# Eight experts on their routed tokens alone: rows scattered to slot tiles, weights picked by a register, outputs gathered back

## The chip, the cores and the metric

The kernel runs on the 8 cores of one Trainium2 chip, each with 16 of the 128 graphs (64 nodes each, so 1,024 rows of 128 features per core). The cores exchange nothing. The metric is the device time of the slowest core, in microseconds (us). Before the change it is 365.48 us (median of 3 runs, 365.23 to 366.31).

## The reference, cut to what matters

```python
x = x + _L0_gnn_ref(_layernorm(x), adj, ...)      # graph attention
x = x + _L0_ffn_ref(_layernorm(x), ...)           # mixture of experts: this change
x = x + _L1_gnn_ref(_layernorm(x), adj, ...)      # graph attention
x = x + _L1_ffn_ref(_layernorm(x), ...)           # slices and a scan

def _L0_ffn_ref(x, Wr, W1s, b1s, W2s, b2s, W1p, b1p, W2p, b2p):
    B, S, D, F, E, K = (8, 1024, 128, 512, 8, 2)
    shared = gelu(x @ W1s + b1s) @ W2s + b2s
    rw = softmax(x @ Wr)
    topw, topi = top_k(rw, K)
    topw = topw / sum(topw)
    mask = sum(one_hot(topi, E) * topw[..., None], axis=-2)
    h = gelu(einsum('bsd,edf->bsef', x, W1p) + b1p)
    priv = einsum('bsef,efd->bsed', h, W2p) + b2p
    return shared + einsum('bsed,bse->bsd', priv, mask)
```

The mask is zero for six of the eight experts of a row. The last layer begins with two products whose biases matter here: `x @ W_fx.T + b_fx`, and a slice logit made of `(x @ W_x.T + b_x) @ W_slice.T + b_slice`, divided by a temperature.

## The kernel before, in words

A core holds its rows `X` as 8 tiles of 128 rows, in two groups of 4 tiles (512 rows); a prime marks the second group. Every engine has its own order of named stages, written out by hand: `FIRST_ORDER` for the first block (`first_layers`: first attention A3 to A13, router A14 to A17 and R, experts H, S, L, Y, T, and the second attention C0 to C12 of group 0), `LAST_ORDER` for the second block (`slices_phase`, and C0' to C12'). Between the blocks all engines meet at a barrier. Inside a block engines wait on semaphores alone, and each runs its stages strictly in order.

The experts are dense. For each of 9 units per group (unit 0 is the shared expert) TensorE runs H: 4 chunks of hidden features, each three matmuls of 512 columns (every number is split in a high and a low bf16 half: hi·hi, hi·lo, lo·hi; lines 523 to 525). ScalarE takes the gelu out of PSUM (line 651), VectorE casts the high half (S, line 752), VectorE makes one chunk and GpSimd three chunks of the low half (L on VectorE, S on GpSimd, line 350). TensorE's Y then runs 4 row tiles x 4 chunks x 3 matmuls of 128 columns (lines 539 to 541), and VectorE's T adds the result times the mask to X (line 773). W casts each expert's weights to its halves as they land in `w_stage`. `Hot` is a run of matmuls on zeros that keeps TensorE busy. The bias of the experts is a matmul with the transposed mask (A18, A19, M2).

In the second block, Fa opens each of the two products of a tile with a matmul of 3 rows that puts the bias into PSUM (lines 1087 and 1097), ahead of three matmuls of 512 columns (lines 1078 to 1080).

Of the kernel before, what the change touches and what calls it, by code (L numbers as in the profile page):

```python
# [11 lines left out]

# [65 lines left out]
R_STEPS = 18  # L78
# [1754 lines left out]
```

## Time and profile before

| | |
|---|---|
| median of 3 runs | 365.48 us |
| the profiled execution | 367.28 us |
| its span on the slowest core (core 7), first to last instruction | 365.6 us |
| spans of the 8 cores | 357.8 to 365.6 us |
| first block, to the barrier | 0 to 186.7 us |
| second block | 186.7 to 365.6 us |

A profile shows one execution. Busy time counts an engine as busy while any instruction of it runs, and matmuls overlap each other: a matmul that the trace shows as 220 ns long may start 55 ns after the one ahead of it, and this spacing, not the length, is what it costs. Instructions that only set registers, branch or wait are not shown.

### The profile page before, as it was taken

To read this page: it belongs to the slowest core of one execution; us is meant where nothing else is said; L and a number is where in the kernel's file an instruction comes from. 1 tells how busy PE (TensorE), PEld (TensorE's weight loads), DVE (VectorE), ACT (ScalarE), POOL (GpSimd) and SP (SyncE) were. 2 spreads that over 40 slices of the span, in tenths; PEclk is the share of its full clock that TensorE was granted. 3 is DMA by queue.
4 is the path that set the end of the run, shared out by engine and by line. 5 is a ranking of instruction groups with operands and counts; after the bars stand their busy time and mean duration, and the time that the engine had idled before them with its cause. 6 is when DMAs were issued, how large, how long until landed. Compare 5 with 4: busy or idle time off the path is not lost. (4 is left out here: it accounts for less than half of the span.)

```text
span 365.6 us, 7500 instructions; the slowest of 8 cores (357.8 to 365.6 us)
## 1 busy us (share of the span) xinstructions
PE 318.4 (87%) x2937; PEld 203.6 (56%) x2937; DVE 284.8 (78%) x587; ACT 170.1 (47%) x296; POOL 165.4 (45%) x127
## 2 busy tenths in 40 slices
PE   7698969976697779699679859999999999999996
PEld 3454446672684475677634633456755546575664
DVE  5467899998899989699789876798487996749720
ACT  1213745853375428564032834478434656222341
POOL 4434367899363786669513210330407121806210
PEclk9695889989699969899688995999999999899999
DMA  5866305000200000400000000000000000000000
GB/s 132 226 158 183 68 2 181 2 2 1 67 3 0 2 0 3 123 2 3 0 2 1 2 3 0 16 0 5 4 3 2 14 2 14 3 23 3 7 8 15
DMA packets 8475, 11.73 MB, mean 32 GB/s; under 512 B 3757, under 2 KB 5303, under 8 KB 8440
## 3 DMA queue, kind: packets, MB, share of 16 engines
q1 hardware_dynamic: 8440, 11.26, 11.6%
q8 instruction: 23, 0.38, 0.5%
q14 instruction: 12, 0.10, 0.1%
HBM read 10.36 MB, written 0.52 MB: 30 GB/s over the span
## 5 line engine op out<-in xcount | busy, mean ns | idle before, releaser
L350 POOL TENSOR_TENSOR g_lo<-g,g_hi 128x1536 bf16<-128x1536 f32 x18 | 59.7, 3320 | 36.0 <-DVE g_hi L752 35.9
L539 PE MATMUL bank<-w_hi,g_hi 128*128 128x128 bf16 x288 | 58.5, 240 | 13.4 <-DVE X L773 5.7
L540 PE MATMUL bank<-w_lo,g_hi 128*128 128x128 bf16 x288 | 58.5, 240 | 0.0
L541 PE MATMUL bank<-w_hi,g_lo 128*128 128x128 bf16 x288 | 58.5, 241 | 0.0
L651 ACT ACTIVATE g<-bank,b 128x512 f32<-128x512 f32 x72 | 44.7, 689 | 29.5 <-DVE g_lo L350 17.0
L539 PEld LDWEIGHTS bank<-w_hi,g_hi 128*128 128x128 bf16 x288 | 31.5, 109 | 15.2 <-issue 14.7
L1444 POOL TENSOR_TENSOR swbd<-em_d,rden_d 64x512 f32<-64x512 f32 x8 | 12.4, 1544 | 44.1 <-DVE rden_d L1491 42.8
L752 DVE CAST g_hi<-g 128x2048 bf16<-128x2048 f32 x18 | 28.5, 1588 | 4.7 <-PE bank L541 3.4
L540 PEld LDWEIGHTS bank<-w_lo,g_hi 128*128 128x128 bf16 x288 | 31.5, 109 | 0.4
L523 PE MATMUL bank<-h2hi,w_hi 128*128 128x512 bf16 x72 | 29.1, 404 | 2.8 <-POOL w_lo L436 2.2
L541 PEld LDWEIGHTS bank<-w_hi,g_lo 128*128 128x128 bf16 x288 | 31.5, 109 | 0.0
L1453 POOL TENSOR_TENSOR xd<-xtok,fd 128x512 f32<-128x512 f32 x8 | 10.0, 1249 | 42.1 <-DVE attT_c L1621 42.1
L524 PE MATMUL bank<-h2lo,w_hi 128*128 128x512 bf16 x72 | 28.8, 401 | 0.0
L525 PE MATMUL bank<-h2hi,w_lo 128*128 128x512 bf16 x72 | 28.6, 398 | 0.0
L436 POOL TENSOR_TENSOR w_lo<-w_stage,w_hi 128x1024 bf16<-128x1024 f32 x9 | 20.4, 2269 | 15.3 <-DVE w_hi L890 15.2
L1436 POOL TENSOR_TENSOR delta<-diag,dtm 128x512 f32<-128x512 f32 x16 | 18.1, 1152 | 6.2 <-DVE dtm L1554 5.6
L773 DVE SCALAR_TENSOR_TENSOR X<-bank,mask,X 128x128 f32<-128x128 f32 x64 | 17.9, 340 | 3.6 <-PE bank L541 3.3
L350 DVE TENSOR_TENSOR g_lo<-g,g_hi 128x512 bf16<-128x512 f32 x18 | 18.5, 1025 | 0.5
L160 DVE TENSOR_SCALAR xh_a<-X,mv_a,rstd_a 128x128 f32<-128x128 f32 x16 | 13.9, 926 | 3.5 <-POOL rstd_a L428 2.1
L1078 PE MATMUL bank<-UT_hi,inw_hi 128*128 128x512 bf16 x40 | 15.7, 393 | 0.0
L1079 PE MATMUL bank<-UT_lo,inw_hi 128*128 128x512 bf16 x40 | 15.7, 392 | 0.0
L1080 PE MATMUL bank<-UT_hi,inw_lo 128*128 128x512 bf16 x40 | 15.6, 391 | 0.0
(298 smaller groups left out, 793.7 us busy)
## 6 DMA issues: line engine op xcount, KB each, us to landing
w_stage<-in_experts SPq DMA_DIRECT2D x9, 512.0 KB, 4.6
inw_stage<-in_in_wT SPq DMA_DIRECT2D x4, 584.0 KB, 4.7
wo_stage<-in_hy_outT SPq DMA_DIRECT2D x4, 256.0 KB, 3.8
X<-in_x SPq DMA_DIRECT2D x2, 256.0 KB, 3.7
out_x<-X SPq DMA_DIRECT2D x8, 64.0 KB, 1.6
adj_a<-in_adj SPq DMA_DIRECT2D x1, 256.0 KB, 4.0
g<-in_W_x SPq DMA_DIRECT2D x1, 256.0 KB
wfx<-in_W_fxT SPq DMA_DIRECT2D x1, 256.0 KB, 5.0
```

Of the source, the lines that this page charges most:

```text
L350: return eng.tensor_tensor(m.g_lo[e % 3][:, chunks, :], m.g32[(E9 * g + e) % 2][:, chunks, :], m.g_hi[e % 3][:, chunks, :], ALU.subtract)
L436: pool.tensor_tensor(m.w_lo[:, e, :], m.w_stage[e % 2][:], m.w_hi[:, e, :], ALU.subtract).then_inc(k_.w_lo, 1)
L523: pe.matmul(psH[k][:], m.w_hi[:, e, f], m.h2hi[:, at], start=True, stop=False)
L524: pe.matmul(psH[k][:], m.w_hi[:, e, f], m.h2lo[:, at], start=False, stop=False)
L525: pe.matmul(psH[k][:], m.w_lo[:, e, f], m.h2hi[:, at], start=False, stop=True).then_inc(c.hidden_ps, 1)
L539: pe.matmul(out, m.g_hi[e % 3][:, k, tok(t)], m.w_hi[:, e, d], start=(k == 0), stop=False)
L540: pe.matmul(out, m.g_hi[e % 3][:, k, tok(t)], m.w_lo[:, e, d], start=False, stop=False)
L541: last = pe.matmul(out, m.g_lo[e % 3][:, k, tok(t)], m.w_hi[:, e, d], start=False, stop=(k == FFC - 1))
L651: act.activation(m.g32[(E9 * g + e) % 2][:, k, :], psH[k][:], ACT.Gelu, bias=m.b1[:, e * FFC + k:e * FFC + k + 1]).then_inc(c.gelu, 1)
L752: dve.tensor_copy(m.g_hi[e % 3][:], m.g32[(E9 * g + e) % 2][:]).then_inc(p.hi, 1)
L773: last = dve.scalar_tensor_tensor(x1, psY[(E9 * g + e) % 2][:, tok(t)].rearrange("p (t o) -> p t o", t=1), m.mask4[:, t, e - 1:e], x1, ALU ...
L1436: last = pool.tensor_tensor(by_head(m.delta[t % 2][d][:]), diag, spread(m.dtm[g % 2][:, t, d * HEADS:(d + 1) * HEADS]), ALU.mult)
```

## The change: what it does

- **Routing.** The router also keeps which expert each of a row's two choices is (`hits`) and its weight (`gate`). D counts the choices per expert with triangular matmuls and gives each (row, choice) a slot: each expert's slots begin at a multiple of 128, so 512 rows x 2 choices take at most 8 + 7 = 15 slot tiles of 128. E gives the expert of each slot tile (`table`).
- **Scatter.** N lays the normalised rows out as 256 bf16 numbers (high and low half, with a 1 in the place of the last feature, which carries the folded bias). I on GpSimd writes them with 8 indirect DMAs per group to a table `slots` in DRAM, which SP reads back in 4 batches (I), and TensorE transposes (V).
- **Experts.** H and Y keep their form for the shared expert (turns 0 to 3). For a slot tile, H and Y each load the expert's number from `table` into a TensorE register and address the weights through it: 12 matmuls of 128 columns for H, 13 for Y (one adds the bias). H of tile k stands three tiles ahead of Y of tile k-3.
- **Gather.** ScalarE copies 4 tiles of outputs, SP writes them to DRAM (Y), GpSimd gathers them with 8 indirect DMAs per group (G), and VectorE adds them times `gate` to X (G, 8+8 steps).
- **Work per turn.** S and L work on 128x512 now; GpSimd and VectorE take every other low half. F subtracts the folded weight row from each expert's first weights by a matmul with `fold`. The biases of the last layer are folded into `weff` and `wfx`, and the two bias matmuls per tile go.

```diff
+R_STEPS = 17
+D_STEPS = 9
+SLOT_TILES = 2 * GW // P + EXPERTS - 1
+BATCHES = -(-SLOT_TILES // TPG)
+ROW = 2 * D
+RING_G, RING_32, RING_H = 8, 4, 3
+
+
+def turn(g, k):
+
+    return FFC * g + k if k < FFC else FFC * GROUPS + SLOT_TILES * g + k - FFC
+
+
+TURNS = (FFC + SLOT_TILES) * GROUPS
+
+
+def batch_tiles(b):
+    return range(TPG * b, min(TPG * b + TPG, SLOT_TILES))
+
+
+def last_turn(g, b):
+    return turn(g, FFC + batch_tiles(b)[-1])
+
+
...
+    "gpsimd": """K0 P1-0 P1-1 P1-2 P1-3 A1 P1-4 P1-5 W-0 W-1 B-0 W-2 W-3 P0-0 B-1 A12 W-4 W-5 L-0 A1' L-2 W-6 W-7 W-8 I A12'
+        L-0' L-2' P0-1 I' L-4 L-6 L-8 L-10 L-12 L-14 L-16 L-18 L-5' P4-0 G L-7' L-9' C1 L-11' P5-0 L-13' P5-1
+        L-15' C10 P5-2 L-17' P5-3 P6-0 P6-1 P6-2 P6-3 G' Z0""",
...
+            def I(g, b):
+
+                sp.wait_ge(h_.sent, 16 * 2 * TPG * (g + 1))
+                after(sp, h_.T_ps, BATCHES * (g - 1) + b + 1)
+                j0, j1 = batch_tiles(b)[0], batch_tiles(b)[-1] + 1
+                load(m.hx[:, j0:j1, :], dram.slots.rearrange("(j p) c -> p j c", p=P)[:, j0:j1, :], hx_in[b])
+
+            def Y(g, b):
+
+                n = BATCHES * g + b
+                sp.wait_ge(d.y_sb, n + 1)
+                j0, j1 = batch_tiles(b)[0], batch_tiles(b)[-1] + 1
+                load(dram.expert_out[g].rearrange("(j p) c -> p j c", p=P)[:, j0:j1, :],
+                     m.ysb[n % 2][:, 0:j1 - j0, :], ys_out[n % 2])
 
             def P0(_g, _k):
...
+            def I(g):
+                pool.wait_ge(h_.rows, g + 1)
+                pool.wait_ge(d.indexed, g + 1)
+                if g == 0:
+                    pool.wait_ge(h_.cleared, 16)
+                for b in range(BATCHES):
+                    after(pool, hx_in[b], 16 * g)
+                for k in range(2):
+                    for t in range(TPG):
+                        pool.indirect_dma_start(out=dram.slots, out_offset=bass.IndirectOffsetOnAxis(ap=m.place[g][:, k, t:t + 1], axis=0),
+                                                in_=m.row[:, t, :], in_offset=None).then_inc(h_.sent, 16)
+
+            def G(g):
+                for sem in ys_out:
+                    pool.wait_ge(sem, 16 * 2 * (g + 1))
+                after(pool, d.combined, g)
+                for k in range(2):
+                    for t in range(TPG):
+                        pool.indirect_dma_start(out=m.got[:, k, t, :], out_offset=None, in_=dram.expert_out[g],
+                                                in_offset=bass.IndirectOffsetOnAxis(ap=m.place[g][:, k, t:t + 1], axis=0)
+                                                ).then_inc(h_.got, 16)
+
+            def B(_g, k):
...
+            def expert_of(g, j):
+                return pe.value_load(m.table[g][0:1, j:j + 1], min_val=0, max_val=EXPERTS)
+
+            def H(g, k):
+                n = turn(g, k)
+                out = psH[n % RING_H]
+                after(pe, c.gelu, n - RING_H + 1)
+                if k < FFC:
...
+                j = k - FFC
+                if j == 0:
+                    pe.wait_ge(h_.table, g + 1)
+                    pe.wait_ge(k_.w_lo, E9)
+                    pe.wait_ge(k_.w1_lo, EXPERTS)
+                    pe.wait_ge(k_.rows, 16 * 5)
+                pe.wait_ge(h_.T, BATCHES * g + j // TPG + 1)
+                base = expert_of(g, j) * (2 * FF)
+                for i in range(FFC):
+                    f, part = bass.ds(base + i * P, P), out[:, i * P:(i + 1) * P]
+                    pe.matmul(part, w_hi[:, f], m.hxT[:, j, 0, :], start=True, stop=False)
+                    pe.matmul(part, w_hi[:, f], m.hxT[:, j, 1, :], start=False, stop=False)
+                    last = pe.matmul(part, w_lo[:, f], m.hxT[:, j, 0, :], start=False, stop=True)
+                last.then_inc(c.hidden_ps, 1)
...
+                j = k - FFC
+                batch = GROUPS + BATCHES * g + j // TPG
+                if j % TPG == 0:
+                    bank_free(batch)
+                out, r = psY[batch % 2][:, tok(j % TPG)], n % RING_G
+                expert = expert_of(g, j)
+                base = expert * (2 * FF)
+                pe.matmul(out, m.ones3[:], m.b2t[:, bass.ds(expert * D, D)], start=True, stop=False)
+                for i in range(FFC):
+                    f = bass.ds(base + (FF + i * P), P)
+                    pe.matmul(out, m.g_hi[r][:, i * P:(i + 1) * P], w_hi[:, f], start=False, stop=False)
+                    pe.matmul(out, m.g_lo[r][:, i * P:(i + 1) * P], w_hi[:, f], start=False, stop=False)
+                    last = pe.matmul(out, m.g_hi[r][:, i * P:(i + 1) * P], w_lo[:, f], start=False, stop=(i == FFC - 1))
+                last.then_inc(c.spent, 1)
...
+            def G(g):
+                dve.wait_ge(h_.got, 16 * 2 * TPG * (g + 1))
+                dve.wait_ge(d.indexed, g + 1)
+                dve.wait_ge(d.shared, g + 1)
+                for k in range(2):
+                    for t in range(TPG):
+                        x1 = X[:, TPG * g + t:TPG * g + t + 1, :]
+                        last = dve.scalar_tensor_tensor(x1, m.got[:, k, t:t + 1, :], m.gate[g][:, k, t:t + 1], x1, ALU.mult, ALU.add)
+                    last.then_inc((h_.half, d.combined)[k], 1)
+                    if k == 0:
...
 
                 pe.wait_ge(v.xlo, g + 1)
                 after(pe, s.em, T)
-                pe.matmul(b_lg[:], m.ones3[:], m.bias3[:, 0:DI], start=True, stop=False)
-                three(b_lg[:], m.h3hi[:, tok(T)], m.h3lo[:, tok(T)], m.weff_hi[:], m.weff_lo[:], False,
+                three(b_lg[:], m.h3hi[:, tok(T)], m.h3lo[:, tok(T)], m.weff_hi[:], m.weff_lo[:], True,
                       True).then_inc(s.lg_ps, 1)
 
                 if t == 0:
@@ -1094,8 +1327,7 @@
                     pe.wait_ge(s.fx, T)
                 else:
                     pe.wait_ge(s.UT_lo, T - 2)
-                pe.matmul(b_fx[:], m.ones3[:], m.bias3[:, DI:2 * DI], start=True, stop=False)
-                three(b_fx[:], m.h3hi[:, tok(T)], m.h3lo[:, tok(T)], m.wfx_hi[:], m.wfx_lo[:], False,
+                three(b_fx[:], m.h3hi[:, tok(T)], m.h3lo[:, tok(T)], m.wfx_hi[:], m.wfx_lo[:], True,
                       True).then_inc(s.fx_ps, 1)
 
```

The order of the stages is moved on every engine. Three places matter below.

TensorE, from the dense experts of before: the end of a hidden chunk (lines 523 to 525), the mask's bias matmuls (line 555), then the first output matmuls (lines 539 to 541).

```order
L523 MATMUL bank<-h2hi,w_hi 128x512
L524 MATMUL bank<-h2lo,w_hi 128x512
L525 MATMUL bank<-h2hi,w_lo 128x512
L555 MATMUL bank<-b,maskT 128x128 x4
L539 MATMUL bank<-w_hi,g_hi 128x128
L540 MATMUL bank<-w_lo,g_hi 128x128
L541 MATMUL bank<-w_hi,g_lo 128x128
```

TensorE now, the start of the first slot tile's Y: the register load from `table`, register arithmetic (ISA and REGISTER_ALU), the bias matmul, and the first of four pieces of three matmuls.

```order
L638 TENSOR_LOAD table
L638 ISA x2
L701 ISA
L701 MATMUL bank<-b2t,ones 128x128
L704 ISA
L704 MATMUL bank<-w_hi,g_hi 128x128
L705 MATMUL bank<-w_hi,g_lo 128x128
L706 REGISTER_ALU
L706 MATMUL bank<-w_lo,g_hi 128x128
```

A slot tile's output has 11 register instructions and one load from memory beside its 13 matmuls; its hidden half has 10 and one beside 12.

GpSimd before, around the second group's second rstd (line 432); `g_lo` is the low half of a unit.

```order
L350 TENSOR_TENSOR g_lo<-g,g_hi 128x1536 [waits bp_hi,be_y_ps,dw_built]
L436 TENSOR_TENSOR w_lo<-w_stage,w_hi 128x1024 [waits k_w_hi]
L432 TENSOR_TENSOR rstd_a<-veps_a,minus_half 128x4 [waits a_veps2]
L491 TENSOR_TENSOR inw_lo<-inw_stage,inw_hi 128x1168 [waits dw_inw_hi]
L350 TENSOR_TENSOR g_lo<-g,g_hi 128x1536 [waits bp_hi,be_y_ps] x5
```

GpSimd now, the same rstd (line 533) and what stands around it: the last weights, the scatter of group 0 (line 509), and that of group 1.

```order
L538 TENSOR_TENSOR w_lo<-w_stage,w_hi 128x512 [waits k_w_hi]
L509 DMA slots<-row,place 1920x256 [waits hx_cleared,be_indexed,hx_rows]
L509 DMA slots<-row,place 1920x256 x7
L533 TENSOR_TENSOR rstd_a<-veps_a,minus_half 128x4 [waits a_veps2]
L389 TENSOR_TENSOR g_lo<-g,g_hi 128x512 [waits bp_hi] x2
L607 TENSOR_TENSOR wfx<-wfx,wfx_end 128x512 [waits dw_large_in]
L509 DMA slots<-row,place 1920x256 [waits hx_in1,hx_in2,hx_in0,hx_in3,be_indexed,hx_rows]
L509 DMA slots<-row,place 1920x256 x7
```

The rstd that group 1's router needs now stands behind eight indirect DMAs, which stand behind the weights of all experts.

VectorE before, the end of the first block (line 353 ends it) and the first rows of the second.

```order
L330 TENSOR_TENSOR h3lo<-bank,h3hi 128x512 [waits g_xhi]
L353 UNCONDITIONAL_BRANCH
L1472 UNCONDITIONAL_BRANCH [waits barrier_Pool_Activation_PE_DVE_SP_release]
L144 BN_STATS stats_c<-X 128x6 [waits be_added]
L144 BN_STATS stats_c<-X 128x6 x3
```

VectorE now, the same place.

```order
L363 TENSOR_TENSOR h3lo<-bank,h3hi 127x512 [waits g_xhi]
L1180 TENSOR_SCALAR neg_a<-neg_a 128x16 [waits dw_a_exp]
L964 SCALAR_TENSOR_TENSOR X<-got,gate,X 128x128 [waits be_shared,be_indexed,hx_got]
L964 SCALAR_TENSOR_TENSOR X<-got,gate,X 128x128 x3
L964 SCALAR_TENSOR_TENSOR X<-got,gate,X 128x128 [waits hx_half]
L964 SCALAR_TENSOR_TENSOR X<-got,gate,X 128x128 x3
L395 UNCONDITIONAL_BRANCH
L1704 UNCONDITIONAL_BRANCH [waits barrier_Pool_Activation_PE_DVE_SP_release]
```

The wait for group 1's gather (`hx_got`) stands ahead of the barrier, on the engine that the barrier waits for.

## Rows read from the trace of the kernel before

**Rows 1.** The page: engines' busy time, and the clock granted to TensorE in 40 slices.

```profile
PE 318.4 (87%) x2937; PEld 203.6 (56%) x2937; DVE 284.8 (78%) x587; ACT 170.1 (47%) x296; POOL 165.4 (45%) x127
PEclk9695889989699969899688995999999999899999
```

**Rows 2.** Busy time by stretch: expert stage to the barrier, then the second block.

```profile
34.00:186.70 152.70, 124.43 (x1214) 91.26 (x1213) 136.14 (x231) 79.38 (x132) 100.61 (x47) 0.88 0.11 32
186.70:365.60 178.90, 167.66 (x1572) 97.93 (x1572) 128.57 (x295) 84.33 (x147) 49.23 (x56) 0.94 0.03 6
```

**Rows 3.** Costliest groups: line, engine, operation, count, busy us, mean ns, idle before.

```profile
L350 POOL TENSOR_TENSOR g_lo<-g,g_hi 128x1536 bf16<-128x1536 f32 x18 | 59.7, 3320 | 36.0 <-DVE g_hi L752 35.9
L539 PE MATMUL bank<-w_hi,g_hi 128*128 128x128 bf16 x288 | 58.5, 240 | 13.4 <-DVE X L773 5.7
L752 DVE CAST g_hi<-g 128x2048 bf16<-128x2048 f32 x18 | 28.5, 1588 | 4.7 <-PE bank L541 3.4
L523 PE MATMUL bank<-h2hi,w_hi 128*128 128x512 bf16 x72 | 29.1, 404 | 2.8 <-POOL w_lo L436 2.2
L773 DVE SCALAR_TENSOR_TENSOR X<-bank,mask,X 128x128 f32<-128x128 f32 x64 | 17.9, 340 | 3.6 <-PE bank L541 3.3
```

**Rows 4.** Timeline of TensorE near 60 us: start, length (us), line, operation.

```profile
59.87 0.22 PE L541 MATMUL bank<-w_hi,g_lo 128*128 128x128 bf16 x1
59.92 0.22 PE L539 MATMUL bank<-w_hi,g_hi 128*128 128x128 bf16 x1
...
61.42 0.38 PE L524 MATMUL bank<-h2lo,w_hi 128*128 128x512 bf16 x1
...
61.63 0.38 PE L525 MATMUL bank<-h2hi,w_lo 128*128 128x512 bf16 x1
```

**Rows 5.** The chain that ended last: a narrow piece of 16 weight loads and matmuls.

```profile
270.10 0.57 PE bank L1210 x16
```

**Rows 6.** Timeline of SP's queue: issues of DMAs.

```profile
14.63 0.58 SPq L357 DMA_DIRECT2D b_x<-in_b_x  x1
56.23 0.33 SPq L357 DMA_DIRECT2D w_stage<-in_experts  x1
```

**Rows 7.** Timeline of GpSimd and VectorE, router of group 0, first and last step.

```profile
26.11 1.02 POOL L432 TENSOR_TENSOR rstd_a<-veps_a,minus_half 128x4 f32<-128x4 f32 x1 [4.74 <-DVE veps_a L154]
38.47 0.19 DVE L885 TENSOR_TENSOR mask<-mask,key 128x32 f32<-128x32 f32 x1
```

**Rows 8.** Timeline of the engines: single operations of 128x512, and of statistics.

```profile
96.68 0.43 DVE L834 CAST h2hi<-hT_a 128x512 bf16<-128x512 f32 x1 [1.23 <-ACT hT_a L698]
97.14 0.69 DVE L836 TENSOR_TENSOR h2lo<-hT_a,h2hi 128x512 bf16<-128x512 f32 x1
81.72 0.87 DVE L144 BATCH_NORM_STATS2 stats_a<-X 128x6 f32<-128x128 f32 x4
61.93 0.56 ACT L673 COPY wh_a<-bank 128x512 f32<-128x512 f32 x1
```

**Rows 9.** The page, DMA issues: KB each, median us from issue to landing.

```profile
w_stage<-in_experts SPq DMA_DIRECT2D x9, 512.0 KB, 4.6
CS<-xs SPq DMA_DIRECT2D x2, 128.0 KB, 2.3
R<-dAT SPq DMA_DIRECT2D x12, 8.0 KB, 1.9
```

**Rows 10.** Timeline at the barrier: last experts' work and first instructions behind it.

```profile
184.38 0.22 PE L541 MATMUL bank<-w_hi,g_lo 128*128 128x128 bf16 x1
...
184.64 1.13 DVE L773 SCALAR_TENSOR_TENSOR X<-bank,mask,X 128x128 f32<-128x128 f32 x4 [0.65 <-PE bank L541]
...
186.72 0.37 PE L1087 MATMUL bank<-bias,ones 3*128 3x512 bf16 x1 [1.68 <-PEq L353]
```

**Rows 11.** Groups of the bias matmuls of the second block.

```profile
L1097 PE MATMUL bank<-bias,ones 3*128 3x512 bf16 x8 | 3.8, 473 | 0.0
L1087 PE MATMUL bank<-bias,ones 3*128 3x512 bf16 x8 | 3.7, 462 | 2.4 <-PEq L353 1.7 <-DVE em_d L1482 0.7
```

More of the change, by code:

```diff
@@ L368, in K1 @@
                 load(m.b1[:], dram.b1, q.products)
-                load(m.b2[:], dram.b2, q.products)
                 load(m.W1[:], dram.L1_gnn_W, q.products)
+                load(m.bias9, dram.bias, k_.bias_in)
             def K2(_g):
@@ L545, in A18 @@
[L545 to L556 removed]
+            w_hi, w_lo = (table[:].rearrange("p e f -> p (e f)") for table in (m.w_hi, m.w_lo))
@@ new lines, in D_ @@
+            def D_(g):
+                pe.wait_ge(h_.m01, g + 1)
+                pe.wait_ge(k_.preset, 1)
+                after(pe, d.indexed, g)
+                pe.matmul(bC[:, 0:TPG * EXPERTS], m.lower[:], m.m01[:].rearrange("p t e -> p (t e)"), start=True, stop=False)
+                for t in range(TPG - 1):
+                    pe.matmul(bC[:, (t + 1) * EXPERTS:TPG * EXPERTS], m.ones_bf[:],
+                              m.m01[:, t:t + 1, :].to_broadcast([P, TPG - 1 - t, EXPERTS]), start=False, stop=(t == TPG - 2))
+                for t in range(TPG):
+                    last = pe.matmul(bC[:, TPG * EXPERTS:(TPG + 1) * EXPERTS], m.ones_bf[:], m.m01[:, t, :], start=(t == 0),
+                                     stop=(t == TPG - 1))
+                last.then_inc(h_.counted, 1)
@@ new lines, in V @@
+            def V(g, b):
+                n = BATCHES * g + b
+                pe.wait_ge(hx_in[b], 16 * (g + 1))
+                pe.wait_ge(w.built, POOL_BUILDS)
+                if n == 0:
+                    pe.wait_ge(k_.w1_lo, EXPERTS)
+                after(pe, h_.T, n)
+                for j in batch_tiles(b):
+                    for half in range(2):
+                        at = (2 * (j % TPG) + half) * P
+                        last = pe.transpose(psX[:].bitcast(BF16)[:, at:at + P], m.hx[:, j, half * D:(half + 1) * D], m.ident_bf[:])
+                last.then_inc(h_.T_ps, 1)
@@ L611, in Hot @@
                 for _ in range(n):
-                    pe.matmul(psH[FFC - 1][:], m.zeros[:, 0:P], m.zeros[:], start=True, stop=True)
+                    pe.matmul(bC[:], m.zeros[:, 0:P], m.zeros[:], start=True, stop=True)
             def K1(_g):
@@ new lines, in D_ @@
+            def D_(g):
+                then = placer(g, 0)
+                totals = bC[:, TPG * EXPERTS:(TPG + 1) * EXPERTS].rearrange("p (e n) -> p e n", n=1)
+                before = bC[:, 0:TPG * EXPERTS].rearrange("p (t e) -> p t e", e=EXPERTS)
+                dve.wait_ge(h_.counted, g + 1)
+                then(dve.tensor_tensor(m.over[:], totals.to_broadcast([P, EXPERTS, TPG]),
+                                       m.steps[:].rearrange("p (e n) -> p e n", e=1).to_broadcast([P, EXPERTS, TPG]), ALU.is_gt))
+                then(dve.tensor_reduce(m.tiles[:], m.over[:], AX_X, ALU.add))
+                then(dve.tensor_tensor_scan(m.ends[:], m.ones[:, 0:EXPERTS], m.tiles[:], 0.0, ALU.mult, ALU.add))
+                then(dve.tensor_tensor(m.starts[:], m.ends[:], m.tiles[:], ALU.subtract))
+                then(dve.scalar_tensor_tensor(m.at[:], m.starts[:].rearrange("p (t e) -> p t e", t=1).to_broadcast(T3), float(P),
+                                              before, ALU.mult, ALU.add))
+                then(dve.tensor_tensor(m.hits[:], m.hits[:], m.at[:].rearrange("p (k t) e -> p k t e", k=1).to_broadcast(
+                    [P, 2, TPG, EXPERTS]), ALU.mult))
+                then(dve.tensor_reduce(m.slot[:], m.hits[:], AX_X, ALU.add))
+                dve.tensor_copy(m.place[g][:], m.slot[:]).then_inc(d.indexed, 1)
```

480 lines of the change are left out of this document (281 added, 199 removed).

## The prediction

> **What bounds the kernel now.** I read the page first, for shares and the granted clock: TensorE busy 87%, VectorE 78%, and a granted clock of nine tenths of 2.4 GHz or more in most slices, with dips [rows 1]. Then the busy time by stretch. From 34 us to the barrier at 186.7 the experts run: VectorE is busy 136 of 152.7 us, TensorE 124, GpSimd 101; behind the barrier TensorE is busy 168 of 179 us [rows 2]. So the expert stage has no single owner: VectorE and TensorE hand work to each other, and both are nearly full. Then the groups. The work to be removed is the output matmuls (line 539 and its two sisters), the hidden ones (line 523 and two), the casts, the low halves and T [rows 3]. Last the timeline, for what a matmul really costs: at the full clock one of 128 columns starts 0.055 us behind the other, one of 512 columns 0.215 us [rows 4]. A unit is 48 of the first and 12 of the second, 2.64 + 2.58 = 5.2 us, so the 18 units are 94 us of TensorE in a stage of 153 us.
>
> **What goes.** Eight dense units per group become 15 slot tiles of 12 + 13 matmuls of 128 columns: 25 x 0.055 = 1.38 us each. On the array 16 x 5.2 = 83.5 us become 30 x 1.38 = 41 us. VectorE's casts fall from 18 x 2048 columns (28.5 us) to 38 x 512, about 38 x 0.43 = 16 us [rows 3, 8], and T's 64 steps (17.9 us) to 32 of the gather plus two adds. GpSimd's low halves fall from 18 x 1536 (59.7 us) to 19 x 512 [rows 3]. If the array were the limit, the change would win about 40 us. The question is what stands in front of the array.
>
> **A slot tile on TensorE.** What sets its pace is the queue that issues. A narrow matmul with its weight load shows the pace of plain issue: 16 pairs in 0.57 us, 0.018 us an instruction [rows 5]. A slot tile issues 25 pairs (50 x 0.018 = 0.90 us), 21 register instructions and 2 loads from memory into a register. No row shows either of the last two. The load: below, 0.018 us as any instruction; above, SP's slowest issue of a DMA, 0.58 us. I take 0.43, inside SP's issues of 0.33 to 0.58 us [rows 6], because this too is an instruction that the queue works through by itself and that goes out to memory. A register instruction: below 0.018 us, above 0.33 us; I take 0.06, close to the lower end, since it touches no memory. So p = 0.90 + 2 x 0.43 + 21 x 0.06 = 3.0 us per slot tile. The ends are 1.38 us (all at 0.018: then the array is the limit) and 9 us (0.90 + 1.16 + 6.9). I let the array's 1.38 us run under the queue's 3.0 us. The Trainium skill (DMA: Bandwidth & Descriptors, Latency and other measured facts) gives a register load from memory a floor of about 0.6 us; no row here shows one, and with it p would be 3.3 us and the total some 9 us more. The same skill (Advanced Engine Details and Errata, Engine Queue Depths) has TensorE's queue 64 deep, which speaks for letting the two overlap; without overlap a tile would be about 0.5 us longer and the total 13 us more.
>
> **An indirect DMA on GpSimd.** None is in the trace. Below: SP's issue, 0.33 us [rows 6]. Above: GpSimd's 128x1536 low half, 3.3 us [rows 3]. I take 1.1 us, next to GpSimd's rstd of 128x4, 1.02 us [rows 7], since the row addresses too are work over 128 partitions that hardly grows with size. Eight are 8.8 us on GpSimd, and landing takes about 2 us more [rows 9].
>
> **When the first slot tile starts.** Group 0's router ends at 38.7 us now [rows 7]. Ahead of it VectorE gets five F (0.69 each) and N (1.1): 43. D and E are 11 small steps, about 0.22 us apart: 45.5. GpSimd's scatter stands behind the weights W-8 of the last expert, and that behind VectorE's S-0 to S-3, A0' to A5', F-6 to F-8 and TensorE's shared Y (52 x 0.055 = 2.9 us): some 8 us of VectorE, 3 of TensorE and the attention's scores. I put the scatter's start at 65. It ends at 74, and only then comes the rstd of group 1 (1.0 us). From that rstd's end to the mask took 38.7 - 27.1 = 11.5 us for group 0 [rows 7], so group 1's routing ends near 86.5. TensorE's order puts D' ahead of H-4, so the first slot tile starts at 87. That gives back the start that dense experts had at 34.
>
> **From there to the barrier.** V-1, Y-3' and the other transposes: 2.9 + 2.5 us. Up to Y-18 stand 15 tiles and three hidden halves of group 1: 16.5 p = 49.5. Then a round trip: ScalarE copies 0.6, SP writes 2.6, GpSimd issues 8.8, landing 2, VectorE adds 16 x 0.28 = 4.5 (from T [rows 10]), C0 and C1 with their rstd 2.5, and S-8' to L-9' on VectorE and GpSimd and C2 make 4 more: 25 us until C3, which stands in TensorE's order between Y-7' and H-11'. In these 25 us TensorE has 4 tiles (12 us) to do, so 13 us are idle. Behind C3: 8 hidden and 11 output halves, 9.5 p = 28.5, and 3.5 us of C stages. Then the tail, fully exposed, because the barrier waits for it: copy and write of Y-3' 3.2, the last weights of P6 on ScalarE and GpSimd ahead of G' 2.5, eight gathers 8.8, landing 2, VectorE 4.5, less the 1.13 us of T and the rest that stood there before (the last matmul to the barrier is 2.3 us in either [rows 10]): 20 us.
>
> Sum: 87 + 5.4 + 49.5 + 25 + 28.5 + 3.5 + 20 = 219 against 186.7: **32 us later at the barrier**.
>
> **Behind the barrier** 16 bias matmuls of 3 x 512 go. They are 3.8 + 3.7 us of TensorE [rows 11], which is busy 94% there, so I count 7 us as gained. Everything else is as before. Cover: the extra POOL presets, F, B and the 1 MB of zeros written to `slots` lie beside the first attention; where they aren't hidden they are in the 4.5 us I gave F and N, with 3 us more at the upper end.
>
> The profiled execution, 365.6 us of span and 367.28 in all, becomes 390.6 and 392.3; it stands 1.8 us above the median, so the median becomes 365.5 + 25 = **390**.
>
> **The rivals.**
> - *Register work is cheap (faster, 0.27).* If loads and register instructions issue at about 0.02 us, or go ahead while the array works, p is 1.5. The barrier comes at 87 + 5.4 + 24.8 + 25 + 14.3 + 3.5 + 20 = 180, and less 7 us the total is 352. For it: plain instructions do issue at 0.018 us [rows 5]. Against: the two loads need an answer from memory before the next address exists. The point of decision is p: with 26 p + 141 - 186.7 - 7 = 0 it is faster below p = 2.0 us.
> - *The same tile, but cheap scatters (0.10, slower still).* At 0.43 us per indirect DMA, 24 of them on the path (I, G, G') save 16 us: 374. Only with p under 2.65 does that pair end faster; those cases are in the first rival.
> - *Register addresses are dear (0.20).* If a matmul with a register address also costs 0.04 us more and a register instruction 0.1 us, p = 0.90 + 0.86 + 2.1 + 1.0 = 4.9, and the total is 390 + 26 x 1.9 = 439. Speaks for it: nothing in the trace was issued with such an address, so 0.018 is not measured for it.
> - *Gain and loss cancel (within 0.3%, 0.03).* p = 2.0 with my latencies: 365.
> - *The dense experts were hidden anyway.* VectorE is busy 136 of 153 us [rows 2]; if it were the only limit, what comes off it would give 12 us of casts and 8 of T back. That is in the sum as the reason why I charge VectorE nothing in the slot tiles: per tile 0.43 + 0.35 us there and 0.69 us of gelu on ScalarE lie under 3 us.
>
> **How the numbers follow.** Forecast 390 with its own range 372 to 415: 0.40; dear addresses 0.20; cheap scatters 0.10; cheap registers 0.27; cancel 0.03. The predicted time is that of the likeliest. For 8 in 10 the range goes to 350, which takes in the cheap-register case, and to 435, which leaves out the far half of the dear one. Faster by over 0.3% (about what this kernel's runs can tell from no change) 0.27, within it 0.03, slower 0.70.
>
> **What would show it.** (1) TensorE's matmuls of a slot tile come in bursts with gaps that end on nothing the profile shows ("issue" or TensorE's own queue), and a tile's 25 matmuls take about 3 us from first to first; under 1.6 us would prove the first rival. (2) The first slot tile starts at 87 us, give or take 8. (3) GpSimd's 8 scatters are about 1.1 us apart and stand ahead of group 1's second rstd. (4) TensorE stands idle some 13 us ahead of C3, on VectorE's x-hat of group 0. (5) About 20 us pass between the last expert matmul and the barrier, against 2.3. (6) The second block is 7 us shorter. The forecast is wrong most likely in p, which is counted 26 times; then in the start at 87, where the attention of group 1 no longer competes with dense experts for VectorE and GpSimd and may run faster than I let it.

## The result and the profile after

The change makes the kernel slower: **449.77 us** median (449.25 to 451.45, 4 runs) against 365.6 us for the kernel before (365.23 to 366.31, 4 runs), ratio 1.231 with a 95% interval of 1.227 to 1.235. The direction was forecast, the size was not: 390 us, range 350 to 435.

The page of the slowest core of the kernel after, span 448.5 us, answers to [rows 1]:

```profile
PE 315.0 (70%) x2755; PEld 205.0 (46%) x2755; DVE 233.7 (52%) x590; ACT 158.4 (35%) x283; POOL 151.9 (34%) x173
PEclk8866865966668786766965555998999999999999
```

VectorE, ScalarE and GpSimd have less to do than before, TensorE about the same, and all of them stand still more. The barrier is now at 275.9 us. Busy time of the same two stretches as [rows 2], with the same columns:

```profile
34.00:275.90 241.90, 139.33 (x1124) 99.44 (x1122) 90.49 (x240) 66.29 (x117) 84.34 (x72) 0.68 0.18 54
275.90:448.50 172.60, 157.66 (x1556) 96.09 (x1556) 127.74 (x295) 84.26 (x147) 49.26 (x56) 0.97 0.03 7
```

The expert stage grew from 152.7 to 241.9 us while VectorE's work in it fell from 136 to 90 us; the second block shrank from 178.9 to 172.6 us. Everything lost lies ahead of the barrier, in three places.

**The front.** First the SyncE queue, then TensorE (what it idled for in brackets), both of the kernel after:

```profile
17.24 1.44 SPq L399 DMA_DIRECT2D w_stage<-in_experts  x2
43.79 0.76 SPq L399 DMA_DIRECT2D w_hi<-hxT  x1
...
52.66 0.84 SPq L399 DMA_DIRECT2D inw_stage<-in_experts  x2
```

```profile
57.82 2.08 PE L742 MATMUL bank<-inw_stage,fold 128*128 128x512 f32 x2 [10.13 <-DMA inw_stage<-in_experts]
74.41 0.26 PE L686 MATMUL bank<-b2t,ones 3*128 3x128 bf16 x1 [11.76 <-DVE g_lo L389]
99.35 1.11 PE L782 MATMUL bank<-ident,xh_a 128*128 128x128 f32 x4 [5.82 <-DVE xh_a L192]
109.96 0.23 PE L663 MATMUL bank<-hxT,w_hi 128*128 128x128 bf16 x1 [1.99 <-ACT g L828]
```

SyncE issues nothing from 18.7 to 43.8 us: stage B waits there for ScalarE's bias parts, and the last experts' weights (W-6, W-7) are queued behind it. F-6 on TensorE waits 10 us for them (9.0 to 10.9 us on the eight cores), and with it everything behind it in order: D, Y-3 (74.4), the second group's attention, and the first slot tile, which starts at 110.0 us.

**The tiles.** TensorE at the full clock: last matmul of an output half, first and last of the next hidden half, first of the next output half. Under it, between the first two of these rows, what TensorE's own queue did (count, min/median/max ns, first start):

```profile
152.66 0.22 PE L706 MATMUL bank<-w_lo,g_hi 128*128 x1
153.55 0.23 PE L663 MATMUL bank<-hxT,w_hi 128*128 128x128 bf16 x1 [0.67 <-issue]
...
154.41 0.22 PE L665 MATMUL bank<-hxT,w_lo 128*128 128x128 bf16 x1
155.49 0.22 PE L701 MATMUL bank<-b2t,ones 3*128 x1 [0.86 <-issue]
```

```profile
L638 PEldq TENSOR_LOAD <-table x1: 315/315/315, 152.8 to 152.8; - x1
L638 PEldq FUSED_REGOPS  x1: 151/151/151, 153.2 to 153.2; - x1
L638 PEldq SEQ_ASSERT  x1: 18/18/18, 153.4 to 153.4; - x1
L663 PEldq FUSED_REGOPS  x1: 46/46/46, 153.5 to 153.5; - x1
```

A half is a burst of 0.9 us and 0.9 us of nothing: the load of the number, its scaling, its bound, the first address sum. From Y-4 (129.17) to Y-18 (182.53) a tile takes 53.4 / 14 = 3.81 us; on the other seven cores it takes 3.79 to 3.85.

**The way to the barrier.** C3 on TensorE, then GpSimd and VectorE ahead of the barrier:

```profile
207.68 1.12 PE L249 MATMUL bank<-ident,xh_c 128*128 128x128 f32 x4 [5.09 <-DVE xh_c L192]
227.83 2.05 PE L266 MATMUL bank<-wh_c,attT_c 128*128 128x128 f32 x8 [4.45 <-DVE wh_c L346]
```

```profile
259.73 2.42 POOL L620 TENSOR_TENSOR wo_lo<-wo_stage,wo_hi 128x512 bf16<-128x512 f32 x2 [7.21 <-ACT wo_hi L927]
262.31 1.02 POOL L518 DMA_INDIRECT got<-expert_out,place  x1 [0.16 <-issue]
...
270.88 0.94 POOL L518 DMA_INDIRECT got<-expert_out,place  x1 [0.27 <-issue]
```

```profile
273.32 2.31 DVE L964 SCALAR_TENSOR_TENSOR X<-got,gate,X 128x128 f32<-128x128 f32 x8 [16.97 <-DMA got<-expert_out,place]
```

The last expert matmul is at 253.8 us; 22 us pass until the barrier [rows 10], and in the last of them eight gathers 1.22 us apart.

### The profile page after: what moved, and what is told of

It reads as the page before. It is cut to its first block and busy times, and to the rows that moved or that the text cites. A ratio compares the mean times of both kernels' runs of the same rounds, so it can differ in the third digit from the quotient of the medians.

```text
span 448.5 us, 7972 instructions; the slowest of 8 cores (442.9 to 448.5 us)
## 1 busy us (share of the span) xinstructions
PE 315.0 (70%) x2755; PEld 205.0 (46%) x2755; DVE 233.7 (52%) x590; ACT 158.4 (35%) x283; POOL 151.9 (34%) x173
## 5 line engine op out<-in xcount | busy, mean ns | idle before, releaser
L944 DVE CAST g_hi<-g 128x512 bf16<-128x512 f32 x38 | 23.6, 632 | 70.5 <-ACT g L828 70.5
L389 POOL TENSOR_TENSOR g_lo<-g,g_hi 128x512 bf16<-128x512 f32 x19 | 23.6, 1241 | 88.8 <-DVE g_hi L944 88.8
L663 PE MATMUL bank<-hxT,w_hi 128*128 128x128 bf16 x120 | 30.9, 263 | 10.9 <-issue 8.9
L706 PE MATMUL bank<-w_lo,g_hi 128*128 x120 | 32.6, 273 | 1.3 <-issue 1.3
L704 PE MATMUL bank<-w_hi,g_hi 128*128 x120 | 32.5, 272 | 1.3 <-issue 1.2
L705 PE MATMUL bank<-w_hi,g_lo 128*128 x120 | 32.6, 272 | 0.7 <-issue 0.7
L665 PE MATMUL bank<-hxT,w_lo 128*128 128x128 bf16 x120 | 31.0, 264 | 1.9 <-issue 1.9
L664 PE MATMUL bank<-hxT,w_hi 128*128 128x128 bf16 x120 | 30.9, 264 | 1.9 <-issue 1.9
L828 ACT ACTIVATE g<-bank 128x512 f32<-128x512 f32 x30 | 17.6, 600 | 19.1 <-remote 14.4
L663 PEld LDWEIGHTS bank<-hxT,w_hi 128*128 x120 | 13.4, 112 | 18.2 <-issue 15.7
L1668 POOL TENSOR_TENSOR delta<-diag,dtm 128x512 f32<-128x512 f32 x16 | 18.1, 1152 | 5.2 <-DVE dtm L1786 4.6
L389 DVE TENSOR_TENSOR g_lo<-g,g_hi 128x512 bf16<-128x512 f32 x19 | 18.1, 955 | 0.7
L518 POOL DMA_INDIRECT got<-expert_out,place x16 | 15.2, 951 | 9.0 <-DMA expert_out<-ysb 5.1
```

The costliest lines, as they stand in the source:

```text
L389: return eng.tensor_tensor(m.g_lo[n % RING_G][:], m.g32[n % RING_32][:], m.g_hi[n % RING_G][:], ALU.subtract)
L663: pe.matmul(part, w_hi[:, f], m.hxT[:, j, 0, :], start=True, stop=False)
L664: pe.matmul(part, w_hi[:, f], m.hxT[:, j, 1, :], start=False, stop=False)
L665: last = pe.matmul(part, w_lo[:, f], m.hxT[:, j, 0, :], start=False, stop=True)
L704: pe.matmul(out, m.g_hi[r][:, i * P:(i + 1) * P], w_hi[:, f], start=False, stop=False)
L705: pe.matmul(out, m.g_lo[r][:, i * P:(i + 1) * P], w_hi[:, f], start=False, stop=False)
```

## The experiments

Theory A: between two halves TensorE's instruction stream works off a load and address sums, and that, not the array, sets the pace. Theory B: g_hi and g_lo, or the low clock, set it. For the front: SyncE's order (D) against other steps (E). For the rest: the indirect transfers and the row of waits ahead of the barrier.

### e1_fixed: constant expert numbers

```
-  return pe.value_load(m.table[g][0:1, j:j + 1], min_val=0, max_val=EXPERTS)
+  return j % EXPERTS + 1
```

> The expert number of slot tile j is the constant j mod 8 + 1, so no register is loaded and no address worked out; the tiles then multiply with weights that are not their own, all else stays. Theory A (load and address arithmetic stand between two halves and the array waits meanwhile: 0.87 us from the last matmul of a half to the first of the next, and 0.24 us for three matmuls in place of 0.17): a tile takes 2.0 to 2.4 us in place of 3.8, the barrier comes 45 to 55 us earlier and the time is 395 to 408 us. Theory B (the halves wait for g_hi and g_lo from VectorE and GpSimd, or the low clock sets the pace): the tile stays above 3.3 us and the time above 435 us.

**413.5 us.** Two output halves in a row on TensorE, with a hidden one between:

```profile
137.15 0.22 PE L701 MATMUL bank<-b2t,ones 3*128 3x128 bf16 x1
137.93 0.22 PE L706 MATMUL bank<-w_lo,g_hi 128*128 128x128 bf16 x1
137.99 0.22 PE L663 MATMUL bank<-hxT,w_hi 128*128 128x128 bf16 x1
138.75 0.22 PE L701 MATMUL bank<-b2t,ones 3*128 3x128 bf16 x1
```

1.60 us a tile and no gap: B is out. But 30 tiles x 2.2 us = 66 us became 36, since waits took their place: Y-7' now stands 9.7 us for g_lo, which GpSimd makes behind the first gathers, and C3 7.4 us for x-hat. The 413.5 us lie 5.5 us above the range that I gave for theory A.

### e2_once and e3_ahead: fewer loads, the same sums

```
+  if (g, j) not in known:
+      known[g, j] = pe.value_load(...)      # e2_once: at the hidden half, kept for the output half
+  for i in range(SLOT_TILES):               # e3_ahead: all 15 ahead of the group's first tile
+      expert_of(g, i)
```

> The number is loaded once for a tile, at its hidden half, and the register is kept for the output half: 30 loads fewer, the address arithmetic stays. Theory A: each load left out takes 0.5 us (load 0.3, its arithmetic 0.15, its bound 0.02) to 0.65 us (the array's idle time) off the path: 15 to 20 us, time 430 to 435 us. Theory B: 448 to 451 us. Theory C (only the address arithmetic costs, the loads run ahead while the array works): within 3 us of 450.

> All 15 numbers of a group are loaded ahead of its first slot tile and kept in registers. Theory A: 60 gaps of 0.65 us less, but two heaps of 15 loads at 0.4 to 0.5 us (6 to 7.5 us each) that TensorE sits through: 60 x 0.65 - 2 x 7 = 25 us less, time 420 to 430 us, the gaps between halves below 0.2 us. Theory C (the arithmetic costs): the gaps stay above 0.5 us and the heaps make it 5 to 15 us slower than 450. Theory B: slower by the heaps alone where TensorE was not late.

**432.2 and 431.9 us**; the second is 2 us above its range. The tile takes 3.06 us with one load and 2.35 us with none (e3_ahead: 11 tiles from 130.23 to 156.08). In e3_ahead the first heap on TensorE's queue, and the tile that waited for it:

```profile
L641 PEldq TENSOR_LOAD <-table x15: 297/301/495, 106.3 to 115.6; - x15
```

```profile
116.32 0.28 PE L669 MATMUL bank<-hxT,w_hi 128*128 128x128 bf16 x1 [9.34 <-issue]
```

So a load with what belongs to it costs 0.75 and 0.71 us of pace, 0.62 and 0.66 us in the two heaps; the address sums cost 2.35 - 1.60 = 0.75 us per tile (at least: 1.60 us is near the array's own 1.38, under which part of them may lie). The two heaps of 9.3 and 9.9 us are more than the 7 expected, which is why e3_ahead gains no more than e2_once. Theory C, that the sums alone cost, is out: one load fewer took 17.6 us off, and without loads the gaps fall to 0.2 us.

### e14_narrow: half the columns, the same stream

```
-  f, part = bass.ds(base + i * P, P), out[:, i * P:(i + 1) * P]
+  f, part = bass.ds(base + i * P, P), out[:, i * P:i * P + NODES]      # moving hxT[..., 0:NODES]; output half likewise
```

> Every matmul of a slot tile moves 64 columns in place of 128: half of each tile's hidden and output columns are not computed, while the number of loads, address sums, weight loads and matmuls stays. Theory Q (TensorE's instruction stream sets the tile's pace and the array's time lies under it, as the prediction had it): a tile stays at 3.7 to 3.8 us, time 446 to 450 us. Theory S (the array's time adds to the loads' and sums' time): 25 matmuls at 0.03 in place of 0.055 us take 0.6 to 0.7 us off each of 30 tiles, time 428 to 434 us.

**448.0 us**, 3.81 us a tile: theory Q. The granted clock was only 0.50 (the lower level, 1.2 GHz) from 130 to 190 us, so half the columns took the same array time there as all of them at the full clock; this run alone is therefore weak. The kernel after itself has the other half of the proof, a hidden half at 1.2 GHz (0.107 us a matmul, a burst of 1.15 us in place of 0.86):

```profile
188.29 0.28 PE L663 MATMUL bank<-hxT,w_hi 128*128 128x128 bf16 x1 [0.21 <-issue]
190.03 0.28 PE L701 MATMUL bank<-b2t,ones 3*128 x1 [0.27 <-issue]
```

1.74 us from half to half, against 1.94 from 153.55 to 155.49 at 2.4 GHz: the slower array only filled the gap. And e14_narrow shows the stream ahead of the array, where Y-3' had kept the array busy: twelve matmuls 0.03 us apart, their load long done.

```profile
120.55 0.19 PE L663 MATMUL bank<-hxT,w_hi 128*128 128x64 bf16 x1
120.58 0.19 PE L664 MATMUL bank<-hxT,w_hi 128*128 128x64 bf16 x1
...
120.87 0.19 PE L665 MATMUL bank<-hxT,w_lo 128*128 128x64 bf16 x1
```

### e4_front, e8_front2, e12_front3: the order in front

```
-  ... W-4 W-5 B HZ P0-0 W-6 W-7 P1-0 W-8 I-0        SyncE
+  ... W-4 W-5 P0-0 W-6 W-7 W-8 B HZ P1-0 I-0        e4_front
   W-4 W-5 I L-0 A1' L-2 W-6 W-7 W-8 A12'            GpSimd in e8_front2 (HZ ahead of K2)
   W-4 W-5 L-0 A1' L-2 I W-6 W-7 W-8 A12'            GpSimd in e12_front3
```

> On SyncE's queue B (bias rows, waits for ScalarE's third part) and HZ (the zeroing of the slots) stand behind W-8 in place of ahead of P0-0, W-6 and W-7. Theory D (the queue order delays the weights' transfers, F-6 waits 10.1 us for them, and H-2, H-3, D and the scatters are late by it): scatters of group 0 start at 77 to 80 us in place of 87, first slot tile at 98 to 104 in place of 110, time 438 to 444 us. Rival E (other steps of that stretch take over: P0-0's wait for GpSimd, W-8 on GpSimd, Y-3 at half the clock): time 446 to 451 us.

> SyncE's order as in e4_front, with the zeroing of the slots ahead of the second set of loads, and on GpSimd the first scatters (I) ahead of L-0, A1', L-2 and W-6 to W-8. Theory D (the front is a matter of queue order): the scatters start at 53 to 56 us, A12' no longer stands behind them, the first slot tile starts at 90 to 97 us, time 425 to 432 us. Rival E (the scatters push L-0, L-2 and so Y-3 and the second group's first layer back by their own 10 us): 435 to 442 us.

> SyncE as in e8_front2; on GpSimd the first scatters stand behind L-0, A1' and L-2 and ahead of W-6 to W-8, since in e8_front2 rstd of the second group (A1') waited 8 us behind them and Y-3 began at 68.6 us in place of 60.6. Theory: Y-3 starts at 60 to 61 us, the scatters end by 71, A12' does not wait, the first slot tile starts at 93 to 99 us, time 428 to 434 us. Rival (W-6 to W-8 behind the scatters hold F-7, F-8 and the tiles as long): 436 to 441 us.

**437.1, 444.0 and 443.2 us.** Theory D holds for SyncE: F-6 no longer waits, Y-3 starts at 60.6 and the first slot tile at 96.6 us. It fails for the scatters, and both later kernels missed what I expected. Pulled ahead they only push A1' or W-6 to W-8 back (first tile at 103.7 and 104.4), and e6_plain below shows why little was to be had: with the scatters gone, GpSimd's rstd of the second group still comes at 97.4 us, because it waits for VectorE. VectorE in turn waits 1.15 us for that rstd, against 2.15 us in the kernel after and 2.94 in e4_front, so the scatters hold the second group up by 1.0 and 1.8 us. GpSimd and VectorE in e6_plain, then VectorE in e4_front:

```profile
87.98 1.73 POOL L508 DMA_DIRECT2D slots<-row  x2
97.42 1.03 POOL L530 TENSOR_TENSOR rstd_a<-veps_a,minus_half 128x4 f32<-128x4 f32 x1 [7.72 <-DVE veps_a L186]
98.49 1.11 DVE L192 TENSOR_SCALAR xh_a<-X,mv_a,rstd_a 128x128 f32<-128x128 f32 x4 [1.15 <-POOL rstd_a L530]
```

```profile
84.81 1.12 DVE L192 TENSOR_SCALAR xh_a<-X,mv_a,rstd_a 128x128 f32<-128x128 f32 x4 [2.94 <-POOL rstd_a L533]
```

### e5_tail and e6_plain: the gathers

```
-  P5-3 P6-0 P6-1 P6-2 P6-3 G' Z0                    e5_tail, GpSimd
+  P5-3 P6-0 P6-1 G' P6-2 P6-3 Z0
-  for t in range(TPG): pool.indirect_dma_start(out=m.got[:, k, t, :], ...)
+  pool.dma_start(m.got[:, k], ...)                  e6_plain, scatters likewise
```

> On GpSimd the second group's gathers (G') stand ahead of P6-2 and P6-3 in place of behind them; those two wait for ScalarE's wo_hi, which ends near 262 us, while the last expert rows have landed near 257. Theory G (the tail of 22 us is waits in a row: last output, its copy and transfer, P6-2 and P6-3, eight gathers, the sum): the gathers start 4 to 5 us earlier, time 444 to 447 us. Rival (the tail hangs on the rows' landing alone): within 1.5 us of 450.

> Each set of eight indirect transfers is two plain ones from the same queue: rows go to slots in token order and come back so; the expert numbers still come from the table, so the tiles compute other rows than the routing asks for, and every other step stays. Theory H (GpSimd is held 10 us by each set, and all four sets lie on the path at least in part: the first behind A12' of the second group, the second ahead of g_lo for Y-4, the third ahead of L-7', the fourth ahead of the barrier): 20 to 30 us less, time 420 to 430 us. Rival (only the last set is exposed): 8 to 10 us less, 440 to 442 us.

**445.6 us** for e5_tail: the gathers start at 257.0 in place of 262.3, as expected. **435.0 us** for e6_plain, without indirect transfers (its rows go in token order and not as routed): Y-4 starts 3.3 us earlier (125.9), C3 6.5 (201.2), and the tail is 15.4 us in place of 22.2, barrier at 262.0. Three sets lie on the path in part, the first with about 1 us; the time is between the two expectations.

### e10_sum, e11_best, e13_best2: do the costs add up?

> Constant expert numbers (e1_fixed), the front order of e12_front3, the gathers ahead of P6-2 and P6-3 (e5_tail) and plain transfers for the indirect ones (e6_plain) together; tiles use other weights and rows than the routing asks. If the costs are in a row: 450 - 36 - 16 - 4 - 12 (e6_plain's 15 less what e12_front3 and e5_tail already take) = 382 us, 376 to 390. If they hide each other, or something else (waits for g_lo, the second layer's chain, the clock) holds the middle: 391 to 405 us. Below 366 us the scheme as such would be ahead of the dense one.

> The reference's result, with what helped: one load of the number per tile (e2_once), the front order of e12_front3, the gathers ahead of P6-2 and P6-3 (e5_tail). In a row: 450 - 17.6 - 16 - 4 = 412 us, 408 to 417. If they overlap: 418 to 426 us. Either way slower than the kernel before.

> The reference's result, from the three edits that each helped alone: one load per tile (e2_once, -17.6), SyncE's order of e4_front (-12.6) and the gathers ahead of P6-2 and P6-3 (e5_tail, -4.1); GpSimd's order in front is left as it was, since e8_front2 and e12_front3 took back 6 us of what e4_front gave. If the costs are in a row: 415.5 us, 412 to 419. If they overlap: 420 to 428 us.

**377.9 us** for e10_sum, in its range, but partly by luck: the expectation counted 16 us for e12_front3's order, which alone gave 6.6. The gains measured one by one (36.3 + 6.6 + 4.1 + 14.8 = 61.8 us) lead to 388, so together they gave 10 us more than apart; the first slot tile starts at 94.3 us, where e12_front3 had 104.4. Even without loads, address sums and indirect transfers the sparse kernel in this order is 3.2% behind the dense one (ratio 1.032, 1.028 to 1.036). **422.2 us** for e11_best, above the 408 to 417 of costs in a row, for the same reason: 450 - 17.6 - 6.6 - 4.1 = 421.7. **415.7 us** for e13_best2, 415.5 expected: here the costs add up, and it is the fastest sparse version that still computes the reference, ratio 1.136.

### e7_fold and e9_fold2: the folded biases alone

```
-  pe.matmul(b_lg[:], m.ones3[:], m.bias3[:, 0:DI], start=True, stop=False)
-  pe.matmul(b_fx[:], m.ones3[:], m.bias3[:, DI:2 * DI], start=True, stop=False)
   GpSimd: A1 W-0 P0-0 W-1 W-2 A12 ... P0-1 A12' ... P0-2       e7_fold
   GpSimd: K0 P0-2 ... A12 W-3 W-4 P0-0 ... A12' P0-1           e9_fold2 (P4-0 on ScalarE behind A16', P0-0 on TensorE behind H-0)
```

> The kernel before with the second block's folded biases alone (W_x and W_fx less their last row, bias rows in its place, the 16 bias matmuls of that block gone); the routing and the experts stay dense. The second block took 172.6 us after the change and 178.9 before: 6.3 us less, so 358 to 361 us if the two parts of the change are independent. Rival (the block got shorter because the sparse part left the clock or the queues in another state): 364 to 368 us.

> The folded biases alone, as in e7_fold, but GpSimd's three new steps stand where it idles: the two memsets in front, the centring of W_x behind W-4 (in e7_fold it waited for its rows at 19.3 us and pushed W-1, W-2 and the router's rstd 3.3 us back), that of W_fx behind A12' of the second group. Theory: the second block's 6 us are then a gain, 359 to 361.5 us. Rival (the steps cost the same wherever they stand, or the block's gain was the clock's): 364 to 368 us.

**368.0 and 361.3 us.** The first missed my 358 to 361 us and is slower than the kernel before (ratio 1.008, 1.005 to 1.012); the second is at the upper end of its range. In both the second block is 7 us shorter, but in e7_fold the barrier comes at 190 to 194 us on the eight cores, against 184 to 188 before. GpSimd there, and then in e9_fold2:

```profile
19.32 1.88 POOL L492 TENSOR_TENSOR g<-g,W_x_end 64x1016 f32<-64x1016 f32 x1 [6.13 <-DMA rows<-in_out_b]
...
29.37 1.02 POOL L435 TENSOR_TENSOR rstd_a<-veps_a,minus_half 128x4 f32<-128x4 f32 x1 [4.00 <-DVE veps_a L155]
```

```profile
26.31 1.02 POOL L435 TENSOR_TENSOR rstd_a<-veps_a,minus_half 128x4 f32<-128x4 f32 x1 [5.60 <-DVE veps_a L155]
...
33.03 2.06 POOL L492 TENSOR_TENSOR g<-g,W_x_end 64x1016 f32<-64x1016 f32 x1
```

The first rstd is the router's [rows 7]; a step that waits for a DMA ahead of two weight casts moved it 3.3 us. That is about half of what the barrier lost; since e9_fold2 moves steps on three engines at once, no run says where the other half went. With the steps moved they cost nothing (barrier at 185 to 187 us), and e9_fold2 is **faster than both kernels**: ratio 0.989, 0.987 to 0.992 against the kernel before.

### e15_probe: do indirect transfers hold up other engines?

> The kernel before with eight indirect transfers more that nobody waits for (128 rows of 32 bytes each, GpSimd, between P6-3 and S-7' of the second group), and nothing else. Theory T (while such transfers run, other engines' instructions come late: in the changed kernel TensorE lost 3.1 us inside one tile at 194 to 199 us and ScalarE's copy of hxT came at 199.0, both during the gathers, and e6_plain has hardly any of it): TensorE shows 2 to 5 us of idle time put down to issue inside runs of matmuls in those 10 us, which the kernel before does not show. Rival (that needs a full queue or large rows): none above 0.3 us; GpSimd is 10 us later at S-7' either way, and the barrier up to 8 us.

One execution, **373.5 us**, so the time is no verdict; the barrier comes at 193 to 195 us on its cores, against 184 to 188 before. TensorE shows no idle time put down to issue inside a run of matmuls between 169 and 182 us, on any of the eight cores: the rival.

## Why the prediction was wrong

The barrier was put at 219 us and came at 276. The 57 us, by the prediction's own steps:

- **The start, 87 us: missed by 23.** The step assumed that VectorE and GpSimd set the front; it never priced the waits of the SyncE queue, where B and HZ had been put ahead of W-6. e4_front gives 13.4 of the 23 us back. The rest lies ahead of the scatters too: in e4_front they start at 73.4 us, where the prediction had 65, with Y-3 waiting 11.8 us there for VectorE's g_lo; the scatters then take 10.3 us in place of 9. From the rstd's end to the first slot tile it is 11.8 us, 11.5 forecast. That the rstd of the second group comes "only then", behind the scatter, is so in the trace but costs only about 1 us (e6_plain).
- **A slot tile, p = 3.0 us: the mechanism right, the size not; 3.8 us.** That the array runs under the stream was right (e14_narrow, and the half at 1.2 GHz). Two terms were mis-sized. The load: 0.43 us assumed, or 0.55 with its two register instructions (scaling and bound) at 0.06; by its own row it is about 0.30 us (up to 0.57), but 0.71 to 0.75 us of pace once its scaling (0.15), its bound (0.02) and the pauses around them count. Two of them make 0.36 of the 0.81 us. The remaining stream, 1.92 us by the prediction (0.90 of issue, 17 register instructions at 0.06), is 2.35, which makes the other 0.43; by their own rows these register instructions are shorter than 0.06 (nine of 0.046, eight of 0.032), so what was too small is the 0.018 us for each plain instruction or what stands between them, and no run tells these apart. The Trainium skill's floor of about 0.6 us for such a load (DMA: Bandwidth & Descriptors, Latency and other measured facts) is twice the load's own row of 0.315 us, and here the row decides; the p = 3.3 worked out with the floor was nearer, because the load's price in pace is larger than its row. The prediction took the Trainium skill's queue of 64 for TensorE (Advanced Engine Details and Errata, Engine Queue Depths) as speaking for overlap; the twelve matmuls 0.03 us apart in e14_narrow agree.
- **From H-4 to Y-18: 73.7 us in place of 54.9.** 16.5 x 0.8 = 13.2 is p; Y-3' ran at half the clock (5.9 us for the 2.9 forecast), after a wait of 2.8 us for g_lo from GpSimd. These are 19. TensorE's pauses of 1.91 and 1.94 us in this stretch (last section) add little: from H-4 to Y-4 it is 19.2 us here and 18.1 on the four cores that show no pauses.
- **The round trip, 25 us: 24.** Right only in the sum: the prediction counted 16 VectorE steps for a group's gather, and there are 8 (2.3 us in place of 4.5), while the gathers took 9.5 us in place of 8.8 and the steps behind them a little more than forecast. TensorE is idle 5 us ahead of C3 (5.1 to 7.0 on the eight cores), not 13: the tiles in it are longer, and in the slowest core it stood still 3.1 us inside one of them.
- **From C3 to the last output half: 46 us in place of 32.** 9.5 x 0.8 = 7.6 is p. C8 waits 4.45 us for wh_c, and the last two halves 2.8 and 2.6 us for g_lo; the prediction had no waits there. Together that is 17 us for the 14 missing, so p and the waits overlap in part.
- **The tail, 20 us: 22.** The gathers start 8.6 us behind the last expert matmul, where 5.7 was forecast, and take 9.5 us in place of 8.8; VectorE's 8 steps take 2.3 us, where 16 were counted for 4.5. So two errors cancel in part. e5_tail shows the order's share: 4 us of ScalarE's and GpSimd's P6 ahead of G'.
- **An indirect transfer, 1.1 us: 1.22 from start to start** (0.95 and a gap of 0.27). Nearly right.
- **Behind the barrier, -7 us: -6.3.** Right, and e9_fold2 has it alone: 187.45 to 359.2 is 171.8 us.

Of the rivals, cheap registers was wrong, dear addresses had p = 4.9; the time came near its 439 by other ways. The scheme's break-even, p = 2.0, was too kind: e10_sum has p = 1.9 from Y-4 to Y-18 (1.6 in a tile that waits for nothing) and cheaper gathers, and is still behind. The range ended at 435 because only p and the indirect transfers were given ends; the start, a sum over four queues, was given none beyond 8 us.

## What to carry to other kernels

A weight address from a table costs TensorE 0.7 us for each load and some 0.08 us for each of the nine address sums of a tile (0.75 / 9). Here a load served 12 or 13 matmuls of 0.055 us, and that was too little array work to cover it: without loads and sums the same tiles take 1.6 us in place of 3.8. Load a number once and keep the register. Before a stage is moved, read each queue for what its waits will hold up: here a wait on SyncE cost 12.6 us, the place of three small steps on GpSimd and of one each on ScalarE and TensorE 6.7 us (e7_fold against e9_fold2), and two low halves ahead of the gathers 4 us.

## What the runs showed of the hardware

While the second set of scatters and the first gathers ran, TensorE stood still inside runs of matmuls for nothing that the profile shows. Inside one output half of the kernel after, with gathers from 187.2 to 196.7 us; and ScalarE's copy of V-2', whose transposes TensorE had issued at 191.5 us:

```profile
196.71 0.27 PE L706 MATMUL bank<-w_lo,g_hi 128*128 x1 [1.26 <-issue]
198.15 0.27 PE L704 MATMUL bank<-w_hi,g_hi 128*128 x1 [1.17 <-issue]
```

```profile
199.02 1.01 ACT L837 COPY hxT<-bank 128x1024 bf16<-128x1024 bf16 x1 [12.70 <-remote]
```

Such pauses sum to 7.0 us on this core, core 7, and to 4.5 to 6.6 us on cores 4 to 6; cores 0 to 3 of the same execution have none, and on core 0 the same copy follows its transposes by 1.1 us. All eleven traces with slot tiles and indirect transfers are like this: the four cores of one die have pauses (0.2 to 9.0 us in sum), in nine traces cores 4 to 7, in e5_tail and e8_front2, which ran on another chip, cores 0 to 3, and the other four have none, but for one of 0.5 us in e3_ahead. e6_plain and e10_sum, which have plain transfers, show none on any core. A register in the matmuls is not needed: e1_fixed has none, and its slowest core, core 0, shows no pause, but core 5 does, while and just after its scatters ran (114.4 to 124.0 us):

```profile
123.89 0.22 PE L664 MATMUL bank<-hxT,w_hi 128*128 128x128 bf16 x1 [1.25 <-issue]
126.08 0.27 PE L664 MATMUL bank<-hxT,w_hi 128*128 128x128 bf16 x1 [1.86 <-issue]
```

So the indirect transfers are needed, and they do not suffice: e15_probe has eight small ones on the dense kernel and no pause on any core, on the chip on which e13_best2 and e14_narrow show them. What singles out one die stays open, and no run took it apart. The pauses cost the kernel little: the median span of the four cores with them is 444.6 us, of the four without 445.8. A trace of one core would not have shown any of this.

The granted clock fell where TensorE stood still more: 0.68 in place of 0.88 from 34 us to the barrier [rows 2]. It cost little in the tiles, whose pace the stream sets, and 3.4 and 3.0 us in the two shared output stages (Y-3 and Y-3' take 6.3 and 5.9 us in place of 2.9).
